# Three bf16 gate products for one f32 product, smaller weight pieces and another order of work around attention

### What does this kernel compute?

```python
q = swish(x @ Wq); k = swish(x @ Wk); v = x @ Wv          # 4 heads of 256
f = log_sigmoid(x @ Wf) / 8;  s = 1 - exp(f)              # gates, 4 heads of 64 slots
# one step per token:
hk = hk * exp(f) + k outer s;  p = softmax((q / 16) @ hk)
hv = hv * exp(f) + s outer v;  o = p @ hv
x = layernorm(x + rmsnorm(o) @ Wo)
hidden = x @ W1 + b1                                      # 1024 -> 4096
act = relu(hidden + c(theta) * sin(theta + 0.1 * hidden))
x = layernorm(x + act @ W2 + b2)
```

### Which lines change?

The gates' logarithm is split into three bf16 parts (one ScalarE copy, three VectorE steps), and three bf16 products with a bf16 triangle replace the f32 product. Wk comes in eight pieces and W1 in sixteen. Pool's steps within a unit stand in another order, and so do ScalarE's and the place of `normalise_out` on VectorE. In the last units one half of v goes earlier, one W1 product later, W1's bank is read before the logits are waited for, and W1's last products of attention's end use a third bank. The statistics of the last group of tokens go from Pool to VectorE.

```diff
+    lgs = at("lgs", 199, [128, 3, 256], BF16)
+    lgr = at("lgr", 200.5, [128, 256], F32)
+    trib = at("trib", 201.5, [128, 128], BF16)
...
             return [qk_item(1, 8 + 2 * u), None, qk_item(1, 9 + 2 * u), None]
         if u < NU - 4:
             return [qk_item(u // 4 + 1, 4 * (u % 4) + i) for i in range(4)]
-        return [("w1", 0, 4 * (u - NU + 4) + i) for i in range(4)]
+        w = [("w1", 0, 4 * (u - NU + 4) + i) for i in range(4)]
+        return w if u + 1 == NU else [w[0], ("v", u + 1, 1), w[1], w[2]]
 
     def mids(u):
 
+        if u < NU - 4:
+            return [("z", u + 1), ("v", u + 1, 0), ("v", u + 1, 1)]
         if u + 1 < NU:
-            return [("z", u + 1), ("v", u + 1, 0), ("v", u + 1, 1)]
+            return [("z", u + 1), ("v", u + 1, 0), ("w1", 0, 4 * (u - NU + 4) + 3)]
         return [("w1", 0, 16), ("w1", 0, 17), None]
 
     START = [qk_item(0, i) for i in range(8)] + [qk_item(1, i) for i in range(8)] + \
...
         plan += [("w1", c, f) for f in range(18 if c == 0 else 0, 32)]
     idx = {it: n for n, it in enumerate(plan)}
-    first_own = idx[("w1", 1, 0)]
-    bank = [n % 2 if n < first_own else (n - first_own) % 4 for n in range(len(plan))]
-    prev = [max([m for m in range(max(0, n - 12), n) if bank[m] == bank[n]], default=None)
-            for n in range(len(plan))]
+    first3, first4 = idx[("w1", 0, 18)], idx[("w1", 1, 0)]
+    bank = [n % 2 for n in range(first3)]
+    bank += [(bank[-1] ^ 1, bank[-1], 3)[i % 3] for i in range(first4 - first3)]
+    bank += [i % 4 for i in range(len(plan) - first4)]
+    prev = [max([m for m in range(n) if bank[m] == bank[n]], default=None) for n in range(len(plan))]
 
 
     w2_piece = {u: None for u in range(NU)}
...
 
+    w1_pieces = {NU - 6: (0, 1), NU - 5: (2, 3), NU - 4: (4, 5), NU - 3: (6, 7, 8), NU - 2: (9, 10, 11),
+                 NU - 1: (12, 13, 14, 15)}
+
...
             load_x(0)
-            for nm, dst, src in (("wk", wk, wk_h), ("wq", wq, wq_h)):
-                for i in range(4):
-                    e.dma_start(out=dst[:, 2 * i:2 * i + 2], in_=src.ap()[:, 2 * i:2 * i + 2]
-                                ).then_inc(S["d_%s%d" % (nm, i)], 16)
-                if nm == "wk":
-                    load_x(1)
+            for i in range(8):
+                e.dma_start(out=wk[:, i], in_=wk_h.ap()[:, i]).then_inc(S["d_wk%d" % i], 16)
+            load_x(1)
+            for i in range(4):
+                e.dma_start(out=wq[:, 2 * i:2 * i + 2], in_=wq_h.ap()[:, 2 * i:2 * i + 2]).then_inc(S["d_wq%d" % i], 16)
             e.dma_start(out=wf[:], in_=wf_h.ap()).then_inc(S["d_wf"], 16)
             for i in range(2):
...
 
+            def load_w1(i):
+
+                b, f = i // 4, 2 * (i % 4)
+                if i == 0:
+                    e.wait_ge(S["pe_fill"], idx[("k", NC - 1, 7)] + 1)
+                elif i == 4:
+                    e.wait_ge(S["pe_fill"], idx[("q", NC - 1, 7)] + 1)
+                elif i == 8:
+                    e.wait_ge(S["pe_L"], NU - 4)
+                elif i == 12:
+                    e.wait_ge(S["pe_fill"], idx[("v", NU - 1, 1)] + 1)
+                e.dma_start(out=w1[b][:, f:f + 2], in_=w1_h.ap()[:, 2 * i:2 * i + 2]).then_inc(S["d_w1_%d" % b], 16)
+
...
             for u in range(NU):
-                if u % 4 == 3 and u // 4 + 2 < NC:
-                    e.wait_ge(S["pe_fill"], idx[("v", u, 1)] + 1)
-                    load_x(u // 4 + 2)
-                elif 5 <= u < 26:
+                if 5 <= u < 26 and w2_piece[u] is not None:
                     i = w2_piece[u]
-                    if i is not None:
-                        e.dma_start(out=w2b_h.ap()[:, 2 * i:2 * i + 2, :], in_=w2_h.ap()[:, 2 * i:2 * i + 2, :]
-                                    ).then_inc(S["d_w2c"], 16)
-                if u == NU - 6:
-                    e.wait_ge(S["pe_fill"], idx[("k", NC - 1, 7)] + 1)
-                    e.dma_start(out=w1[0][:], in_=w1_h.ap()[:, 0:8]).then_inc(S["d_w1_0"], 16)
-                if u == NU - 4:
-                    e.wait_ge(S["pe_fill"], idx[("q", NC - 1, 7)] + 1)
-                    e.dma_start(out=w1[1][:], in_=w1_h.ap()[:, 8:16]).then_inc(S["d_w1_1"], 16)
-                    e.wait_ge(S["pe_L"], NU - 4)
-                    e.dma_start(out=w1[2][:], in_=w1_h.ap()[:, 16:24]).then_inc(S["d_w1_2"], 16)
-                if u == NU - 1:
-                    e.wait_ge(S["pe_fill"], idx[("v", NU - 1, 1)] + 1)
-                    e.dma_start(out=w1[3][:], in_=w1_h.ap()[:, 24:32]).then_inc(S["d_w1_3"], 16)
+                    e.dma_start(out=w2b_h.ap()[:, 2 * i:2 * i + 2, :], in_=w2_h.ap()[:, 2 * i:2 * i + 2, :]
+                                ).then_inc(S["d_w2c"], 16)
+                for i in w1_pieces.get(u, ()):
+                    load_w1(i)
+                e.wait_ge(S["dv_Z"], u + 1)
+                e.tensor_tensor(sml[:, 36:40], sml[:, 4:8], sml[:, 4:8], ALU.mult).then_inc(S["po_zz"], 1)
+                e.wait_ge(S["po_zz"], 2 * u + 1)
+                e.tensor_scalar(sml[:, 8:12], sml[:, 36:40], 256.0 * EPS, 0.0, ALU.mult, ALU.add).then_inc(S["po_zz"], 1)
+                if u + 1 < NU:
+                    gate_P(u + 1)
                 if has_update(u):
                     n = updates_before(u)
                     e.wait_ge(S["dv_hkT"], n + 1)
...
                     e.tensor_copy(hkb[:], hkc[:].rearrange("p h a m -> p (h a) m")).then_inc(S["po_hkb"], 1)
+
+                e.wait_ge(S["po_zz"], 2 * u + 2)
+                e.wait_ge(S["ac_osq"], 4 * u + 4)
+                e.tensor_tensor(sml[:, 16:20], sml[:, 12:16], sml[:, 8:12], ALU.add).then_inc(S["po_rt"], 1)
+                e.wait_ge(S["po_rt"], u + 1)
+                if u >= 1:
+                    e.wait_ge(S["dv_on"], 4 * u)
+                e.tensor_tensor(sml[:, 20:24], sml[:, 16:20], NHALF.broadcast_to([128, 4]), ALU.pow
+                                ).then_inc(S["po_r"], 1)
+                if u % 4 == 2 and u // 4 + 2 < NC:
+                    e.wait_ge(S["pe_fill"], idx[("v", u + 1, 1)] + 1)
+                    load_x(u // 4 + 2)
+                if has_update(u):
+                    n = updates_before(u)
                     e.wait_ge(S["dv_hv"], n + 1)
                     e.wait_ge(S["d_ebc%d" % (u % 2)], 16 * eb_uses[u])
                     e.tensor_tensor(hvb[(u + 1) % 2][:], hvt[:], ebc[u % 2][:].rearrange("p (r a) -> p r a", a=1)
                                     .broadcast_to([128, 2, 256]), ALU.mult).then_inc(S["po_hvb"], 1)
-                e.wait_ge(S["dv_Z"], u + 1)
-                e.tensor_tensor(sml[:, 36:40], sml[:, 4:8], sml[:, 4:8], ALU.mult).then_inc(S["po_zz"], 1)
-                e.wait_ge(S["po_zz"], 2 * u + 1)
-                e.tensor_scalar(sml[:, 8:12], sml[:, 36:40], 256.0 * EPS, 0.0, ALU.mult, ALU.add).then_inc(S["po_zz"], 1)
-                if u + 1 < NU:
-                    gate_P(u + 1)
                 if u >= 1:
                     x1_stats(u - 1)
-
-                e.wait_ge(S["po_zz"], 2 * u + 2)
-                e.wait_ge(S["ac_osq"], 4 * u + 4)
-                e.tensor_tensor(sml[:, 16:20], sml[:, 12:16], sml[:, 8:12], ALU.add).then_inc(S["po_rt"], 1)
-                e.wait_ge(S["po_rt"], u + 1)
-                if u >= 1:
-                    e.wait_ge(S["dv_on"], 4 * u)
-                e.tensor_tensor(sml[:, 20:24], sml[:, 16:20], NHALF.broadcast_to([128, 4]), ALU.pow
-                                ).then_inc(S["po_r"], 1)
-                if u >= 1:
                     x1_norm(u - 1)
             x1_stats(NU - 1)
             x1_norm(NU - 1)
...
                 e.tensor_tensor(xr[g % 2][:], xr[g % 2][:], b2r[:], ALU.add).then_inc(S["po_xr"], 1)
                 n = 5 * g
+                if g == NU - 1:
+                    e.wait_ge(S["dv_yv"], 6)
+                    e.tensor_tensor(sml[:, 49:50], sml[:, 44:45], NHALF, ALU.pow).then_inc(S["po_yr"], 1)
+                    continue
                 e.wait_ge(S["dv_y"], 2 * g + 2)
                 e.tensor_tensor(sml[:, 40:41], sml[:, 32:33], sml[:, 33:34], ALU.add).then_inc(S["po_y"], 1)
...
                 e.tensor_tensor(sml[:, 42:43], sml[:, 48:49], sml[:, 48:49], ALU.mult).then_inc(S["po_y"], 1)
-                if g == NU - 1:
-                    e.wait_ge(S["ac_ysq"], g + 2)
-                    e.tensor_tensor(sml[:, 34:35], sml[:, 34:35], sml[:, 35:36], ALU.add).then_inc(S["po_ysum"], 1)
-                    e.wait_ge(S["po_ysum"], 1)
...
                     w = wk if kind == "k" else wq
-                    if c == 0 and f % 2 == 0:
-                        e.wait_ge(S["d_w%s%d" % (kind, f // 2)], 16)
+                    if c == 0 and kind == "k":
+                        e.wait_ge(S["d_wk%d" % f], 16)
+                    elif c == 0 and f % 2 == 0:
+                        e.wait_ge(S["d_wq%d" % (f // 2)], 16)
                     if kind == "k" and f == 0:
...
                     if c == 0 and f % 8 == 0:
```

(106 more changed lines are left out.)

### What did one profiled run look like?

How to read it: one execution, slowest core, us unless ns; L and a number is a source line. 1 busy time by engine, 2 the same in 40 slices (tenths; PEclk the granted TensorE clock), 3 DMA queues, 4 the chain that set the end, 5 groups by cost and what they waited for, 6 DMA issues and landing times.

```text
span 1565.2 us, 25699 instructions; the slowest of 8 cores (1557.4 to 1565.2 us)
## 1 busy us (share of the span) xinstructions
PE 1505.6 (96%) x8448; PEld 725.7 (46%) x8448; DVE 702.1 (45%) x1377; ACT 561.4 (36%) x1095; POOL 508.9 (33%) x807
## 2 busy tenths in 40 slices
PE   5988999999999999889999999999999999999997
PEld 2444555555555554434444444444444444444443
DVE  0144444444444445563263363462552543642632
ACT  2544555555555555342042141130230320320410
POOL 2055666665666665442200201201102102002002
PEclk9999999999999999999999999999999999999999
DMA  9934455535454566659103103104003022031001
GB/s 149 156 59 101 101 118 130 115 99 116 102 115 102 115 139 134 123 118 296 65 0 95 41 1 99 37 1 121 14 12 114 11 63 72 1 81 70 25 28 54
DMA packets 75789, 132.82 MB, mean 85 GB/s; under 512 B 45166, under 2 KB 49292, under 8 KB 73228
## 3 DMA queue, kind: packets, MB, share of 16 engines
q1 hardware_dynamic: 65292, 88.72, 20.3%
q0 software_dynamic: 10368, 42.47, 15.5%
HBM read 114.89 MB, written 50.36 MB: 106 GB/s over the span
## 4 chain that ended last, share of the span: by engine, by line
PE 88%; DMA 4%; ACT 2%; issue 2%; DVE 2%; POOL 1%; POOLq 0%; DVEq 0%; ACTq 0%; SPq 0%
PE ps L628 27%; PE ps L465 27%; PE ps L440 13%; PE ps L485 7%; PE ps L456 5%; PE ps L425 2%; PE ps L448 2%; DMA eblr<-ebl_scr 2%; DMA wk_s<-wk 1%; PE ps L618 1%; PE ps L588 1%; DMA ebl_scr<-eb 1%; DMA xc<-xt 1%; PE ps L508 1%; PE ps L470 1%
## 5 line engine op out<-in xcount | busy, mean ns | idle before, releaser
L465 PE MATMUL ps<-x1t,w 128*128 128x512 bf16 x2048 | 448.6, 380 | 6.0 <-DVE uu L670 5.7
L465 PEld LDWEIGHTS ps<-x1t,w 128*128 128x128 bf16 x2048 | 199.1, 98 | 247.7 <-issue 12.7
L842 ACT ACTIVATE sn<-ps,fwork 128x512 bf16<-128x512 f32 x256 | 175.9, 688 | 261.5 <-PE ps L465 253.0
L670 DVE SCALAR_TENSOR_TENSOR uu<-sn,fwork,ps 128x512 bf16<-128x512 bf16 x256 | 191.1, 746 | 128.5 <-ACT sn L842 128.3
L401 POOL TENSOR_TENSOR small<-small 128x1 f32<-128x1 f32 x32 | 6.2, 193 | 663.8 <-DVE yp L784 663.8
L628 PE MATMUL ps<-w,acl 128*128 128x512 bf16 x992 | 219.2, 379 | 0.0
L628 PE MATMUL ps<-w,ach 128*128 128x512 bf16 x992 | 219.2, 379 | 0.0
L934 ACT ACTIVATE junky<-yp 128x1024 bf16<-128x1024 f32 x31 | 32.8, 1058 | 406.2 <-DVE yp L784 393.3
L784 DVE SCALAR_TENSOR_TENSOR yp<-ps,xr 128x512 f32<-128x512 f32 x64 | 41.7, 689 | 257.4 <-PE ps L628 250.9
L628 PEld LDWEIGHTS ps<-w,acl 128*128 128x128 bf16 x992 | 97.1, 98 | 117.0
L628 PEld LDWEIGHTS ps<-w,ach 128*128 128x128 bf16 x992 | 97.1, 98 | 117.0
(11 more groups left out here) (123 smaller groups left out, 1568.8 us busy)
## 6 DMA issues: line engine op xcount, KB each, us to landing
xres<-x SPq DMA_DIRECT2D x32, 512.0 KB, 5.8
x1f_scr<-x1f SPq DMA_DIRECT2D x32, 512.0 KB, 3.1
xr<-x1f_scr SPq DMA_DIRECT2D x32, 512.0 KB, 3.2
y<-yp SPq DMA_DIRECT2D x31, 512.0 KB, 2.6
xc<-xt POOLq DMA_DIRECT2D x8, 1024.0 KB, 12.6
x1b_scr<-x1f POOLq DMA_DIRECT2D x32, 256.0 KB, 7.2
w2b_scr<-w POOLq DMA_DIRECT2D x16, 512.0 KB, 8.9
w<-w POOLq DMA_DIRECT2D x4, 2048.0 KB, 18.5
```

The source lines that it names most:

```text
L465: k = mm(out[:], w1[f // 8][:, f % 8, dc, :], x1t[:, dc, :], start=dc == 0, stop=dc == 7)
L670: v.scalar_tensor_tensor(uu[m % 2][:], sn[m % 2][:], CC[:, f:f + 1], ps[bank[n]][:], ALU.mult, ALU.add).then_inc(S["dv_u"], 1)
L842: act(sn[m % 2][:], src[:], AF.Sin, scale=0.1, bias=BS[:, f:f + 1]).then_inc(S["ac_fill"], 1)
```

### How fast was the old version?

| what | value |
|---|---|
| time, median of 3 runs (lowest to highest) | 1566.03 us (1565.99 to 1570.02) |
| the profiled execution: its time, its span on the slowest core | 1566.77 us, 1565.2 us |
| busy: TensorE, VectorE, ScalarE, Pool | 1505.6, 702.1, 561.4, 508.9 us |
| TensorE's wait for the first piece of Wk | 17.1 us |
| TensorE busy in 0 to 60, 60 to 90, 90 to 200 us | 42.85, 25.48, 103.08 us |
| TensorE busy in 200 to 600, 600 to 700 us | 396.31, 83.90 us |
| TensorE busy in 740 to 1550 us | all of 810 us |
| one VectorE step, 128x256 f32 from f32 (L724) | 0.43 us |
| one ScalarE step, 128x256 f32 from f32 (L833) | 0.42 us |

### What did the forecast say?

TensorE was taken to bound the kernel, busy 1505.6 of 1565.2 us. The terms, 6 - 3 + 4 + 4 + 3 + 3 + 11 + 1 + 1 = 30 us, less a discount, gave 1540 us, range 1531 to 1551.

### Faster or slower?

The edit saved 0.64% of the run time.

The changed kernel takes 1557.3 us (median of four, 1556.01 to 1558.08) beside 1566.53 us for the kernel before: a ratio of 0.9936, with a 95% interval of 0.9918 to 0.9953. It is 9 us faster; forecast were 26. In some executions, of whatever kernel, the cores of one half of the chip run longer at a lower clock; only undisturbed ones are counted, and where an experiment left too few of them for an interval, its times are given one by one.

What follows compares the result with a forecast made beforehand.

Steps and rivals of the forecast that it cites:

- the wait for x: Attention, load of xc: started before x1's normalisation, it ends TensorE's 4.1 us wait; counted as 4 us.
- q: ScalarE's late q eviction costs TensorE 2.9 us and goes too; counted as 3 us.
- the slow products behind waits: After the two long waits products ran slower for some microseconds; counted as 3 us saved.
- the end of attention: Waits for uu, 13.1 us: earlier tail, third bank and smaller W1 pieces take 10, plus 1 us of slow products.
- waits that only move: Discount taken off the sum of 30 us, for waits that move elsewhere and are not removed.
- The gates: Gate sums in 32 units: f32 product 0.59 us, three bf16 products about 0.39; about 6 us saved.
- the split stands exposed: First two units: one ScalarE and three VectorE steps stand between logarithm and product; about 3 us lost.
- moving normalise_out: First units: normalise_out stands ahead of the logits on VectorE; moving it takes away 4 of 5.3 us of waits.
- The finer pieces of Wk: Start: smaller Wk pieces let TensorE begin earlier, but the same transfers limit x1; counted as 1 us.
- The statistics of the last tokens: Very end: the chain between last residual and L808 is 2.8 us; steps on VectorE save about 1 us.
- the strongest way to be slower: Pool's later scaled state and the split's VectorE work: 1.2 us more wait per unit, 38 us added, about 1574 us.

### Why the forecast gain was 17 us too large

The direction was right and most of the places too, the size was not: 26 us were forecast and 9 measured, and 1557.3 us lies above the range of 1531 to 1551.

Attention runs in 32 units of 128 tokens, and chunks of 512 tokens are loaded ahead as xc. The main cause of the measured gain is that TensorE no longer stops between units 4 and 28: 465.7 us before, 454.1 after. The early load of x's next chunk gives 4.3 us of these 11.6; put alone into the kernel before it made the whole time 4.9 us shorter (ratio 0.9969). On core 3 of the kernel before, TensorE waited 4.1 us for that load, and the granted clock over 11 us around it was 0.69. The cheaper gate products give 2.7 us. The remaining 4.6 us are left to the new order of ScalarE and Pool, which ends the waits of up to 0.6 us for the last q of a chunk: with the early load alone they stay at 3.4 us on every core, and with the new order and the load of x put back they are gone. The other 1.2 us of that order were not traced to a wait. The prediction had 4 for the wait for x, 3 for q, and 3 for the slow products behind waits; in these units 8.9 us came of them. The orders are not free to choose from: with the load of x put back to its old place in the changed kernel it takes 1.4% more than the kernel before, since the new order ends x1's normalisation 3.6 us later.

The step that failed is the one on the end of attention. It said that the waits for VectorE's reading of W1's banks (the waits for uu), 13.1 us, would fall by 10, and 1 us of slow products with them, and it took this as time won. The waits did fall, to 1.2 us on the slowest core and 4.8 at most on another. But behind them stood the weights. On the slowest core TensorE then waited 6.3 us for W1, whose sixteen pieces are issued unit by unit just ahead of use, and 5.1 us for W2, and slow products followed. From unit 28 to the first W2 product the gain is 4.9 us, and 3.6 are lost again in the stretch behind it (7.0 on the slowest core): 1.3 us where 11 were counted. The prediction took 4 us off its sum for waits that only move; here alone it was almost 10.

That the waits for weights took the gain is shown by taking them away. With W1 in four whole loads the waits for W1 vanish, and the kernel has a ratio of 0.9897. With that, and with most of W2's second half not loaded, there are no waits for weights and it takes 1547.0 us, 10 us less than the change and 20 us less than the kernel before. The way from unit 28 to TensorE's end is then 8.9 us shorter than before, instead of 0.7. So most of what attention's end should have given is there, and waits for transfers take it back. It is not only the place of the loads in the queue: with W2's first half issued earlier W2 was never waited for, but W1's last quarter came 7.0 us late on core 3, and the kernel took 1562 to 1564 us where the kernel before took 1570 beside it. An order of the loads that keeps the gain with all of W2 loaded was not found.

The gates were mis-sized. Their saving was taken as 0.2 us a unit from the durations of rows, 0.59 us for f32 and 1.05 us for eight bf16 products. A row's duration holds the overlapping end of its last product. The distance to the next start is 0.53 us with f32 and 0.42 to 0.43 with three bf16 products, so 0.10 to 0.11 us a unit: 3.5 us instead of 6. The Trainium skill, page "FP8 and Floating Point Precision", section "TensorE Precision Notes", counts four passes for a true f32 product; three bf16 ones save one. As an estimate from that page, one pass of 256 columns at 2.4 GHz is 0.107 us, and the trace agrees with 0.10 to 0.11. In the first two units the split stands exposed ahead of the product; that was put at 3 us, and its waits cost 4.0. With the f32 product back the ratio was 0.9926 beside 0.9936: the two sides cancel, where 3 us net were counted.

For the first units the number was nearly right and the reason only half. 4 us were counted for moving normalise_out, VectorE's normalisation of the attention output, behind the logits, and with the f32 product back units 0 to 4 take 63.8 us instead of 67.4. But the wait for p fell by 2.0 us and not by 4, from 5.3 to 3.3. The rest came mostly with the products that had run slow behind the longest of these waits: in the kernel before the granted clock of core 3 was 0.72 from 88 to 94 us, and core 5, the only one that kept 1.00 there, took 64.3 us for these units where the others took 67.1 to 67.8. The prediction had the slow products in another term. Moving normalise_out alone was not tried.

The finer pieces of Wk gave nothing where 1 us was counted: the first product starts 0.9 us sooner on the slowest core, but TensorE then waits 1.2 us for the second chunk of x, and with the f32 product back unit 0 still begins 1.8 us later than before (median; 64.8 to 69.6 us on single cores, 64.6 to 66.6 before). No run has the old pieces of Wk in the changed kernel, so the cause of that loss stays open. The statistics of the last tokens gained 0.5 instead of 1 us: from the start of the last residual to the normalisation it is 2.96 us after 3.49.

What the prediction named as the strongest way to be slower did not happen: with Pool's new order and a busier VectorE the scaled state hkb could have come late in every unit, but no wait of TensorE for it shows in the changed kernel.

### What carries over to other kernels?

When a stage is sped up, follow each transfer whose buffer that stage frees to the place where its data is needed: a wait that is removed counts only up to the next arrival, here W1 and W2 at the end of attention. Price a short product by the distance between starts and not by its row's duration. A reordered engine moves everything behind it, DMA issues too, so the issue that the next stage lives on has to be looked at in the new order. A wait and the slow products behind it are one price and belong in one term.

### What did the runs show of the hardware?

A late arrival costs more than its wait. The wait of 4.06 us for x on core 3 of the kernel before came with a granted clock of 0.69 over 11 us, and moving the load made that stage 6.3 us shorter on this core, 2.6 to 5.5 on the others, and the whole time 4.9. The Trainium skill, page "TensorE: Matmul & The Clock Gate", section "What's actually happening", has exactly two levels of the clock, 1.2 and 2.4 GHz; the trace agrees in that sixteen W2 products take 3.61 us at full clock and up to 5.20 us where they begin at the lower level.

The large loads and the tiny ones of one core disturb each other across queues. The transfer that copies the gates' decay to all partitions, 128 KB, landed on core 3 in 3.2 us in the median of the kernel before and 4.0 of the changed one, in up to 19.4 us beside whole 2 MB loads of W1 and in up to 7.0 us beside pieces of 512 KB. With whole loads in the changed kernel that delay held TensorE up for at most 1.0 us on a core, and the pieces that cured it cost 3 to 6 us (2.8 by the plain times, 0.9936 less 0.9897 of the time by the ratios).
